# Attention scores: each half of a score tile waits for its own bank's exponential

## The edit

Before, TensorE waited ahead of a pair until half-tile n - 2 had gone through its exponential (counter `exp_done` at n - 1), and then issued both matmuls. Now the wait stands ahead of each matmul with its own count: the first half waits for half-tile n - 3, the second for half-tile n - 2, as before. No other line is changed.

```diff
-                if n >= 2:
-                    pe.wait_ge(exp_done, n - 1)
                 for hf in range(2):
+                    if n + hf >= 3:
+                        pe.wait_ge(exp_done, n + hf - 2)
                     rows = slice(KR * hf, KR * (hf + 1))
                     p.matmul(ST[:, st_bank(h, j, hf), :], k_op[par][rows, j * 128:(j + 1) * 128],
                              q_exp[par][rows, :], start=True, stop=True).then_inc(st_done, 1)
```

## What the kernel has to compute

```python
xn, xfn = layernorm(layernorm(x)) , layernorm(ctx)            # 1024x128, 6404x96
q, k, v = xn @ q_w + q_b, xfn @ k_w + k_b, xfn @ v_w + v_b    # 16 heads of 8
att = einsum('bthd,bnhd->btnh', q, k) / sqrt(8)
w = softmax(att, axis=2)                                      # over the 6404 keys
x = x + einsum('btnh,bnhd->bthd', w, v)
x = x + ffn(layernorm(x))                                     # 8 experts, low-rank parts
```

## Baseline

| | before |
|---|---|
| median of three runs | 1238.63 us |
| the profiled execution | 1237.88 us, span 1236.2 us |
| TensorE (PE) busy | 1122.0 us (91%) |
| VectorE (DVE) busy | 1077.5 us (87%) |
| ScalarE (ACT) busy | 999.8 us (81%) |
| granted TensorE clock, mean | 0.968 |

### Its profile

The page is one execution under the profiler, slowest core; times in us unless marked ns, Lnnn a source line. Parts: engine busy times, 40 slices in busy tenths (PEclk is TensorE's granted clock), DMA queues, the critical chain, the costliest instruction groups (busy, mean ns, idle before and its releaser), DMA issues.

```text
span 1236.2 us, 26608 instructions
## 1 busy us (share of the span) xinstructions
PE 1122.0 (91%) x10760; PEld 415.8 (34%) x10760; DVE 1077.5 (87%) x1254; ACT 999.8 (81%) x1855; POOL 169.9 (14%) x215
## 2 busy tenths in 40 slices
PE   2777888999999999999999999999999998968997
PEld 1444322222222222222222222222222222434776
DVE  7778799999999999999999999999999970036997
ACT  1564577999999999999999999999999999756442
POOL 5445300000000000000000000000000000002886
PEclk9689699999999999999999999999999999978999
DMA  6422201010101010101021110101010107002100
GB/s 166 118 77 75 64 16 35 24 36 23 43 17 43 16 44 16 43 16 43 19 55 24 36 36 24 36 23 43 17 43 17 31 10 125 1 1 101 69 20 18
DMA packets 48450, 51.51 MB, mean 42 GB/s; under 512 B 23479, under 2 KB 37997, under 8 KB 48199
## 3 DMA queue, kind: packets, MB, share of 16 engines
q1 hardware_dynamic: 47375, 49.75, 15.8%
q10 hardware_dynamic: 952, 0.07, 0.1%
HBM read 38.99 MB, written 10.80 MB: 40 GB/s over the span
## 4 chain that ended last, share of the span: by engine, by line
DVE 52%; PE 28%; issue 5%; SPq 4%; ACT 4%; DMA 3%; POOL 3%; POOLq 0%; DVEq 0%
DVE space L930 45%; PE AC L1293 13%; PE PS L1280 8%; PE PS L1201 5%; POOL probs L588 3%; ACT probs L746 3%; DVE k_op L1087 3%; DMA k_parts<-space 2%; SPq L325 2%; SPq L337 1%; SPq L327 1%; PE PS L1441 1%; DVE x_sb L1074 1%; DMA v_all<-la_parts 1%; DVE mvx L809 1%
## 5 line engine op out<-in xcount | busy, mean ns | idle before, releaser
L746 ACT ACTIVATE probs<-PS 128x512 f32<-128x512 f32 x1600 | 867.6, 595 | 79.2 <-PE PS L1280 62.2
L930 DVE TENSOR_REDUCE space<-PS 128x2 f32<-128x1024 f32 x780 | 857.2, 1176 | 20.4 <-PE PS L1201 19.8
L1293 PE MATMUL AC<-probs,v_head 128*32 128x256 f32 x6400 | 510.1, 393 | 2.8 <-ACT probs L746 0.6
L1280 PE MATMUL PS<-q_exp,k_op 64*128 64x512 bf16 x1600 | 313.6, 388 | 18.1 <-ACT probs L746 13.6
L1201 PE MATMUL PS<-k_op,q_max 64*128 64x512 bf16 (+1 forms) x1560 | 297.0, 377 | 25.7 <-DVE space L930 25.7
L1293 PEld LDWEIGHTS AC<-probs,v_head 128*32 128x32 f32 x6400 | 128.0, 108 | 258.5 <-issue 137.8
L1280 PEld LDWEIGHTS PS<-q_exp,k_op 64*128 64x128 bf16 x1600 | 77.3, 93 | 352.6 <-ACT probs L746 326.8
L1201 PEld LDWEIGHTS PS<-k_op,q_max 64*128 64x128 bf16 x1560 | 89.2, 109 | 70.6 <-DVE space L930 42.9
L588 POOL TENSOR_TENSOR probs<-k_op 128x512 f32<-128x512 f32 x64 | 79.6, 1276 | 135.3 <-ACT k_op L787 134.4
L550 POOL TENSOR_TENSOR mparts_all<-negmax,zero 128x8 bf16<-128x8 f32 x15 | 3.0, 200 | 657.2 <-DVE negmax L938 657.2
L1087 DVE TENSOR_TENSOR k_op<-PS,space 128x1024 f32<-128x1024 f32 x64 | 74.4, 1218 | 13.1 <-PE PS L1429 9.9
(11 more groups left out here) (207 smaller groups left out, 460.9 us busy)
## 6 DMA issues: line engine op xcount, KB each, us to landing
k_op<-k_parts SPq DMA_DIRECT2D x30, 312.0 KB
k_op<-k_parts SPq DMA_DIRECT2D x30, 192.0 KB
k_parts<-space SPq DMA_DIRECT2D x36, 128.0 KB, 2.4
k_op<-k_parts SPq DMA_DIRECT2D x30, 96.0 KB
v_all<-la_parts SPq DMA_DIRECT2D x24, 96.0 KB
space<-lb_parts SPq DMA_DIRECT2D x16, 128.0 KB, 7.3
q_parts<-space SPq DMA_DIRECT2D x7, 256.0 KB, 3.0
q_max<-q_parts SPq DMA_DIRECT2D x32, 56.0 KB
```

Of the source, the lines that this page charges most:

```text
L746: s.activation(probs[:, j % PR, hf * HALF:(hf + 1) * HALF], ST[:, st_bank(h, j, hf), :], ACT.Exp).then_inc(exp_done, 1)
L930: v.tensor_reduce(blockmax_v[par][:, c, kb, :], MU[:, u % 2 * 2:u % 2 * 2 + 2, 0:w], axis=AX.X, op=ALU.max).then_inc(mx_done, 1)
L1280: p.matmul(ST[:, st_bank(h, j, hf), :], k_op[par][rows, j * 128:(j + 1) * 128], q_exp[par][rows, :], start=True, stop=True).then_inc(st_do ...
L1293: ins = p.matmul(AC[32 * q:32 * q + VW, c0:c1], v_head[par][:, j, :], probs[:, j % PR, hf * HALF + c0:hf * HALF + c1], start=(k == 0 and p ...
```

## Timing with the edit

The changed kernel takes 1235.09 us (median of ten runs, 1233.30 to 1238.21), the kernel before 1238.49 us in the same series. The ratios in this text come with the series; they are not exactly the quotients of the two medians, and differ from them by up to 0.001.

A forecast was written before the change was run, and what follows sets the result against it. The prediction took VectorE to bound fifteen of sixteen heads and ScalarE the last. It summed 1238.6 - 0.3 + 0.2 to about 1238.5 us, 8 times in 10 between 1237.0 and 1240.6.

The forecast's parts named there:

- VectorE sets the pace of the first fifteen heads: Fifteen of sixteen heads: VectorE, busy 294.35 of 300 us in the middle stretch, sets the pace; its maxima take 857.2 us.
- this idle time, 1.4 us in each head: VectorE's 20.4 us of idle time before the maxima, nearly all behind the max products of L1201, 1.4 us per head.
- The extra wait costs little: TensorE, every pair: one more wait, mostly absorbed by 2.1 us of slack over 50 pairs; 0.2 us counted for leakage.
- The feared stagger of the two matmuls: Score pairs on TensorE: two matmuls that start together (0.39 us for the pair) might start staggered.
- The way to 1246 us: Every pair: second wait costs 0.05 us, 6 us over fifteen heads, 2 us in the last; slower by over 0.2%: 0.15.
- It leaves the second matmul's condition as it was ... So they start when they started: Score pairs: second matmul, max unit and value products keep their start times; only the first half-tile can come sooner.
- 62.2 us of waiting for scores: ScalarE's waits on L1280 sum to 62.2 us; in the head shown, none was seen behind TensorE's wait for an exponential.
- 0.3 us of gain: Last head, without maxima and paced by ScalarE: 0.3 us counted as won back in the stretch of lowered clock.
- 0.2 us of price: The added wait per pair on TensorE: 0.2 us counted for what may leak out of its slack.
- up to 1 us: Last head, lowered clock, ScalarE busy 18.43 of 20 us: up to 1 us of its 1.57 us idle time given back.

## Afterwards

### Why the prediction was wrong

The kernel became 3.4 us faster. 1.85 us of it are shown stage by stage: scores came sooner, because the old common wait had held TensorE and ScalarE in a ring, 1.1 us of it at the short key block of the first fifteen heads and 0.5 us in the last head. What is left, 1 to 1.5 us, is not shown to have one cause; part of it goes with TensorE's granted clock.

**VectorE sets the pace of the first fifteen heads: right except at one place.** It is busy 294.8 of 300 us after the change as well, and its reductions follow each other at 1.13 us in both kernels wherever the keys come in full blocks. Nothing was won there. At the short key block, the last 256 keys of a head, it stands idle behind TensorE (0.49 us ahead of the reduction that follows), and there the gain of these heads lies. The prediction had this idle time, 1.4 us in each head, and did not ask what TensorE waited for.

**The extra wait costs little: right.** 0.2 us were counted, and no row shows any cost. The wait is part of the weight load that stood there anyway; TensorE has 10760 weight loads in the new program as in the old. The feared stagger of the two matmuls exists, 0.18 us in every second pair of the last head and 0.05 to 0.07 us in two pairs at the short block of a head, but only where the first half could go ahead; it delays nothing. The way to 1246 us, a second matmul held back in every pair, did not come.

**"It leaves the second matmul's condition as it was ... So they start when they started": this is the step that failed.** The prediction took it that, as the second matmul of a pair and all work behind it wait for the same exponential as before, only the first half-tile could come sooner. The condition is the same, but it is met sooner. The second half waits for the exponential two half-tiles back, and that exponential had itself started late, because the score it reads was the first half of the pair before, held back by the old common wait. Pair, first exponential, next pair: in the last head before the change this ring takes 0.42 us from the pair's start to the exponential's, 0.60 us for the exponential and 0.06 us to the next pair, 1.08 us in all, which was exactly one slot. The change opens it, and a slot takes 1.067 us. At the short key block of the other heads, where VectorE needs only 0.69 us for a reduction and waits for TensorE, the same ring paced TensorE (pairs every 1.08 us before, two in 2.07 us after); there the gain reaches the end. With the change in those five slots of fifteen heads alone a head fell from 58.37 to 58.28 us.

**ScalarE's hidden waits were not seen because they were looked for in the idle column.** That column charged ScalarE 62.2 us of waiting for scores before and 63.5 us after. But one exponential lasts 0.60 us while the next can start 0.48 us after its start, so up to 0.12 us of waiting disappears under the overlap. Start to start they show: with the old wait 582 and 493 ns by turns in the last head, with the new one 477, 478, 684 and 494 ns, a sum of 2133 ns for four in place of 2150. The Trainium skill, page "Perfetto Trace Analysis", section "Optimizing Scalar/DVE Operations", says that ScalarE's engine time has an overhead of about 51 ns on PSUM and that the latency in a profile counts more, since the acknowledgement of the write overlaps the next instruction. With one element per cycle at 1.2 GHz (the Trainium skill, page "ScalarE: Activation LUTs", section "What ACT_TABLE_LOAD costs") that makes an estimate of 478 ns for 512 elements; the trace's usual shortest distance, 477 ns, agrees.

**The sum.** Counted were 0.3 us of gain and 0.2 us of price. In stretches at full clock the traces show, from the end of one head's maxima to that of the next, fourteen times from head to head: 1.14 us less in all (815.50 to 814.36 us, means of three and of two traces); from there to the copy of the last sums 0.71 us less (78.03, the mean of the two traces without half clock there, to 77.32); together 1.85 us, ratio 0.9985. (What the first head wins ahead of that is hidden by half clock there, which lasts from 7 to 10 us of it in these traces.) Of this the short block is 1.1 us (1.08 us with the change in its five slots alone) and the last head 0.5 us (77.84 to 77.32 us with the other heads as changed). The short block is the largest single cause that is shown.

**The clock.** 1.85 us is a bit more than half of what was measured: 3.4 us (1.7 to 4.7), and 4.2 us (2.1 to 5.2) in a second series. The old kernel, measured in both places, gave ratios of 0.9995 and 0.9999, but its medians in one series lay 1.5 us apart. Over all executions on record the changed kernel averages 1234.8 us (22 executions) and the kernel before 1237.7 us (121), which makes the gain 2.9 us and leaves about 1 us beyond the 1.85.

Part of what remains goes with the granted clock, which the prediction had only as "up to 1 us" in the last head. Over the executions whose clock was recorded its mean is 0.9700 in the 46 whose whole last head has the new wait and 0.9686 in the 111 of the kernel before, a difference of 0.0014 with a standard error of 0.0004; of 1236 us that is some 3.6 us less at half clock. Among the 111, executions with 0.001 more of clock were 0.43 us shorter, so an estimate from these two figures is 0.6 us of gain. Where in the kernel this lies can be said only from the eleven traces.

First, at the start of the last head TensorE waits 1.59 us with the old wait there and 1.10 us with the new one. Beside the longer wait the clock fell to half for 3.4 us in three of six traces, which costs 1.34 us (64.36 against 63.01 us for the last head, of the kernel before); beside the shorter one in none of five.

Second, behind the last head the first stretch of half clock lasted 13.65 us in all four traces whose whole last head has the new wait, and 17.07 us in all seven others, though the code there is the same. What this is worth is not shown. From the copy of the last sums to the end it is 142.8 us on average in the four (141.3 to 144.4) and 143.8 us in the seven (142.8 to 144.8), and a second stretch of half clock, some 41 us behind the last sums, comes and goes in both groups: none, twice 3.4 and once 6.8 us in the four, three times none and four times 6.8 us in the seven. With no second stretch it took 141.3 us in the four against 142.8 to 143.0, with 6.8 us of it 144.4 against 144.2 to 144.8.

With the last head alone changed the kernel was 2.6 us and 2.0 us faster in two series, of which its own shorter time explains 0.5. So the length of the first stretch goes with the wait of the whole last head, and the mean clock does too. By what path stays open: the longer busy time of TensorE there (37.3 of 40 us against 34.9) is one candidate, the moment at which the last head ends is another, as the four shorter stretches began 3.8 to 4.0 us behind the copy of the last sums and the seven longer ones 2.3 to 3.5 us behind it. Whether three of six against none of five is more than chance stays open too.

Of the clock's gate the Trainium skill says (page "TensorE: Matmul & The Clock Gate", section "What's actually happening") that the slow state is the resting one and activity lifts it, and that its timing runs free of the kernel's start. The traces agree as far as they go: 1.00 throughout the heads 1 to 14, where TensorE is 95 to 97% busy, and the kernel before met the fall in its last head in one of three traces.

**The range.** 1237.0 to 1240.6 us was too narrow also because the profile before was one execution: with single runs of one kernel 7 us apart and a clock stretch worth 1.3 us that comes and goes, a small effect can't be placed to 2 us from one trace.

### What to carry to other kernels

When one wait covers two instructions, ask not only what the earlier one wins, but follow the ring: which instruction makes the event that the later one waits for, and did that instruction start late because of the same wait? A wait shorter than the overlap of two instructions never shows as idle time, so look at distances from start to start and compare them with the shortest distance in the same trace. And where a kernel's effect is 0.3%, take it stage by stage from the trace, with stretches of half clock set apart, before the whole time is explained.

### What the runs showed of the hardware

- A single wait of TensorE in an otherwise full stage can go with a fall of its clock: beside a wait of 1.59 us there were 3.4 us at half clock (1.2 GHz) in three of six traces, beside one of 1.10 us in none of five; the heads before the last have waits of up to 0.81 us and stayed at full clock once it had risen. It is a count, and no run varied the wait alone.
- The two score matmuls, on different rows of the array, start 3 ns apart when both may go, with a wait on each weight load as with a wait on the first alone. A wait of its own that is already met costs nothing that the trace shows.
- From the start of a score matmul (64x512, bf16) to that of the exponential that reads it there are 0.42 us, and from the end of an exponential to the weight load that waits for it 0.05 us, the same in both kernels.
